# Scattering source scores beside the placed edges, loads in quarters, and two places for node tiles

### Which function is being tuned?

```python
h = jnp.maximum(_layernorm(x, axis=-1), 0.0)
xl = h @ W_lin + b_lin
s_i, s_j = xl @ W_att[:hc], xl @ W_att[hc:]
alpha = s_i[row] + s_j[col] + b_att
alpha = jnp.where(alpha >= 0, alpha, 0.2 * alpha)
alpha = jnp.exp(alpha - segment_max(alpha, row)[row])
alpha = alpha / (segment_sum(alpha, row)[row] + 1e-16)
out = segment_sum(alpha[:, :, None] * xl.reshape(n, H, C)[row], col)
...
x = x + out
```

### What was edited?

The scatters of source scores move from `attend` into `place_edges`, one after each of the first 49 steps; their target rows are computed in `split_tables`. The loads of edge rows and of source scores go in quarters, and two small loads of neighbouring rows move from SP's queue to ACT's. In `node_stage`, where there are features to take in and the products are at most 32 wide, `tiles` and `p_in` get two places and the steps are written out. That holds for layer2, mid2, layer3, mid3 and last.

```diff
 def place_edges
-            with pool.Fori(0, STEPS) as i:
-                for g in range(2):
...
+            for i in range(NT):
+                scatter(i, 0)
+                scatter(i, 1)
+                nc.gpsimd.indirect_dma_start(k["si_start"], bass.IndirectOffsetOnAxis(ap=start[:, i:i + 1], axis=0),
+                                             score[:, i, 0:NH], None).then_inc(filled, 16)
+            with pool.Fori(NT, STEPS) as i:
+                scatter(i, 0)
+                scatter(i, 1)
+            pool.wait_ge(filled, 16 * NT)
 def node_stage
+    made_w = max([width for _, width, _ in products], default=0)
+    two = 2 if feat and made_w <= D3 else 1
-        tiles = tb("tiles", [P, NG, P]) if feat else None
+        tiles = tb("tiles", [P, two, NG, P]) if feat else None
-        p_in = s.enter_context(nc.psum_tensor(tag + "_p_in", [P, NG + 1, P], fp32))
+        p_in = [s.enter_context(nc.psum_tensor(f"{tag}_p_in{n}", [P, NG + 1, P], fp32)) for n in range(two)]
-        p_made = s.enter_context(nc.psum_tensor(tag + "_p_made", [P, 2, NG + 1, P], fp32))
+        p_made = s.enter_context(nc.psum_tensor(tag + "_p_made", [P, 2, NG + 1, P if two == 1 else D3], fp32))
...
+            if two == 2:
+                for i in range(NS - 1):
+                    step(i)
+            else:
+                with engine.Fori(0, NS - 1) as i:
+                    step(i)
...
-                    pe.wait_ge(ahead, i * n_ahead + n_ahead)
+                    if two == 1:
+                        pe.wait_ge(ahead, i * n_ahead + n_ahead)
+                    else:
+                        pe.wait_ge(ahead, i * n_ahead)
...
-            pe.sem_inc(fed, 1)
+            pe.sem_inc(fed, two)
...
-                    dve.wait_ge(fed, i + 2)
+                    dve.wait_ge(fed, i + (two + 1))
 def split_tables
+            nc.gpsimd.iota(node[:], [[P, NT]], base=EP, channel_multiplier=1).then_inc(counted, 1)
...
+            v.tensor_tensor(start[:], k["offset"][:, 0, :], f1[:, 1], ALU.add)
 def attend
-            sp.dma_start(ed[:], by_span).then_inc(loaded, 16)
-            sp.wait_ge(reset, 1)
-
-            sp.dma_start(edge[1:KC, 0:1], by_span[0:KC - 1, SPAN - 1, 0:1], allow_slow_non_contiguous=True).then_inc(loaded, 16)
-            sp.dma_start(edge[0:KC - 1, 1:2], by_span[1:KC, 0, 0:1], allow_slow_non_contiguous=True).then_inc(loaded, 16)
-            sp.wait_ge(filled, 16 * (NT + 1))
+            for n in range(4):
+                a = slice(n * SPAN // 4, (n + 1) * SPAN // 4)
+                sp.dma_start(ed[:, a, :], by_span[:, a, :]).then_inc(loaded, 16)
             sp.wait_ge(spare, 1)
-            sp.dma_start(si, k["si_start"][0:EP, :].rearrange("(c e) f -> c e f", c=KC)).then_inc(si_loaded, 16)
-            sp.wait_ge(si_loaded, 16)
+            by_start = k["si_start"][0:EP, :].rearrange("(c e) f -> c e f", c=KC)
+            for n in range(4):
+                a = slice(n * SPAN // 4, (n + 1) * SPAN // 4)
+                sp.dma_start(si[:, a, :], by_start[:, a, :]).then_inc(si_loaded, 16)
+            sp.wait_ge(si_loaded, 64)
...
-            for t in range(NT):
-                nc.gpsimd.indirect_dma_start(k["si_start"], bass.IndirectOffsetOnAxis(ap=start[:, t:t + 1], axis=0),
-                                             score[:, t, 0:NH], None).then_inc(filled, 16)
...
+            act.wait_ge(reset, 1)
+
+            act.dma_start(edge[1:KC, 0:1], by_span[0:KC - 1, SPAN - 1, 0:1], allow_slow_non_contiguous=True).then_inc(loaded, 16)
+            act.dma_start(edge[0:KC - 1, 1:2], by_span[1:KC, 0, 0:1], allow_slow_non_contiguous=True).then_inc(loaded, 16)
```

More of the change, by code:

```diff
@@ L315, in count_keys, with place_edges @@
     return {"raw": raw, "klo": klo, "khi": khi, "iota_b": iota_b, "above_b": above_b}
-def place_edges(nc, k, key, sj_parts):
+def place_edges(nc, k, key, sj_parts, score, start):
     iota_b, klo, khi, raw, above_b = (key[n] for n in ("iota_b", "klo", "khi", "raw", "above_b"))
@@ L353, in place_edges @@
                        "looked", "weighed", "summed"))
-        sent, mulled, drawn_up, placed, rowed, scat0, scat1, passed, ready = s.enter_context(semaphores(
-            nc, "sent", "mulled", "drawn_up", "placed", "rowed", "scat0", "scat1", "passed", "ready"))
+        sent, mulled, drawn_up, placed, rowed, scat0, scat1, filled, passed, ready = s.enter_context(semaphores(
+            nc, "sent", "mulled", "drawn_up", "placed", "rowed", "scat0", "scat1", "filled", "passed", "ready"))
         scattered = (scat0, scat1)
@@ L593, in _, with scatter @@
                 pool.dma_start(k["credit"][g:g + 1, :], k["gate"][:, 0:2]).then_inc(scattered[g], 16)
-            with pool.Fori(0, STEPS) as i:
-                for g in range(2):
[L596 to L607, removed]
+            def scatter(i, g):
+                pool.wait_ge(rowed, i * 2 + (g + 1))
+                pool.wait_ge(placed, i * 2 + (g + 1))
+                pool.wait_ge(summed, i * 4 + (2 * g + 2))
+                pool.wait_ge(drawn_up, i * 2 + (g + 1))
+                pool.sem_inc(passed, 1)
+                for u in range(U):
+                    nc.gpsimd.indirect_dma_start(
+                        k["edges"], bass.IndirectOffsetOnAxis(ap=place[:, g, u:u + 1], axis=0),
+                        row[:, g, u, :], None).then_inc(scattered[g], 16)
+            for i in range(NT):
[7 more added lines that the diff above has]
+            pool.wait_ge(filled, 16 * NT)
             for g in range(2):
@@ L646, in over_steps, with step @@
         def over_steps(engine, first, rest):
-            for part in first:
-                part(0)
-            with engine.Fori(0, NS - 1) as i:
+            def step(i):
                 for n in range(max(len(first), len(rest))):
@@ L655, in over_steps, with place_of @@
                         part(i + 1)
+            for part in first:
+                part(0)
+            if two == 2:
[4 more added lines that the diff above has]
+                    step(i)
             for part in rest:
                 part(NS - 1)
+        def place_of(i):
+            return i % 2 if two == 2 else 0
         def columns(i):
-            return tiles[0:feat].rearrange("p t d -> p (t d)"), acc[0:feat, bass.ds(i * (NG * P), NG * P)]
+            return tiles[0:feat, place_of(i)].rearrange("p t d -> p (t d)"), acc[0:feat, bass.ds(i * (NG * P), NG * P)]
         if feat and norm:
@@ L666, in _, with stage @@
             def _(pool):
-                with pool.Fori(0, NS) as i:
+                def stage(i):
                     pool.wait_ge(fed, i + 1)
@@ L672, in _ @@
                     nc.gpsimd.tensor_copy(*columns(i)).then_inc(staged, 1)
+                if two == 2:
+                    for i in range(NS):
+                        stage(i)
+                else:
+                    with pool.Fori(0, NS) as i:
+                        stage(i)
         @block.scalar
@@ L722, in feed @@
                         if weight is None:
-                            last = nc.tensor.transpose(p_in[:, u, 0:feat], tiles[0:feat, u, :], ident[0:feat, 0:feat])
+                            last = nc.tensor.transpose(p_in[place_of(i)][:, u, 0:feat], tiles[0:feat, place_of(i), u, :], ident[0:feat, 0:feat])
                         else:
-                            last = nc.tensor.matmul(p_in[:, u, 0:landed], tiles[0:feat, u, :], weight, start=True, stop=True)
+                            last = nc.tensor.matmul(p_in[place_of(i)][:, u, 0:landed], tiles[0:feat, place_of(i), u, :], weight, start=True, stop=True)
                     last.then_inc(fed, 1)
@@ L759, in ready @@
                 if feat:
-                    dve.wait_ge(fed, i + 2)
+                    dve.wait_ge(fed, i + (two + 1))
                 for op in land:
-                    op(v, at(i), p_in[:, 0:NG, 0:landed]).then_inc(ahead, 1)
+                    op(v, at(i), p_in[place_of(i)][:, 0:NG, 0:landed]).then_inc(ahead, 1)
                     c += 1
@@ L1821, in _, with split_tables @@
             nc.vector.tensor_tensor(k["batt_all"][:], k["batt_all"][:], pa[:, 1, :], ALU.add)
-def split_tables(nc, k, score, sj_parts):
+def split_tables(nc, k, score, sj_parts, start):
     X, H, arena, count, dinv = (k[n] for n in ("X", "H", "arena", "count", "dinv"))
@@ L1834, in split_tables @@
         alone = s.enter_context(nc.sbuf_tensor("sp_alone", [P, NT], fp32))
-        stored, rooted, rounded, left, rounded2, steps = s.enter_context(semaphores(
-            nc, "stored", "rooted", "rounded", "left", "rounded2", "steps"))
+        node = s.enter_context(nc.sbuf_tensor("sp_node", [P, NT], i32))
+        f1 = s.enter_context(nc.sbuf_tensor("sp_f1", [P, 2, NT], fp32))
+        stored, rooted, rounded, left, rounded2, counted, steps = s.enter_context(semaphores(
+            nc, "stored", "rooted", "rounded", "left", "rounded2", "counted", "steps"))
         block = s.enter_context(nc.Block())
@@ L1848, in _ @@
             sp.wait_ge(stored, 16)
```

(49 more changed lines are left out.)

### Where does the old version spend its time?

How to read it: one execution, slowest core, us unless ns; L and a number is a source line. 1 busy time by engine, 2 the same in 40 slices (tenths; PEclk the granted TensorE clock), 3 DMA queues, 4 the chain that set the end, 5 groups by cost and what they waited for, 6 DMA issues and landing times. The chain is left out here.

```text
span 6460.3 us, 147365 instructions
## 1 busy us (share of the span) xinstructions
PE 5031.0 (78%) x38886; PEld 3405.3 (53%) x38887; DVE 3612.6 (56%) x7749; ACT 3119.3 (48%) x7884; POOL 2806.2 (43%) x2743
## 2 busy tenths in 40 slices
PE   6669999997038999999788667777667998996675
PEld 3468888886015555555576444444444554544232
DVE  9778888886776666666566666666662001002001
ACT  7679999997004444444476566666651001001000
POOL 0047777776406777777300577777760000000000
PEclk9889999998558899999898888888878998997988
DMA  1010000000103333333464555555545655656886
GB/s 45 2 3 3 3 3 3 3 3 14 23 0 104 106 106 106 107 107 106 127 167 130 135 139 139 140 140 140 140 122 182 196 174 180 196 167 244 290 333 218
DMA packets 580921, 734.23 MB, mean 114 GB/s; under 512 B 117132, under 2 KB 495958, under 8 KB 580470
## 3 DMA queue, kind: packets, MB, share of 16 engines
q1 hardware_dynamic: 494098, 611.49, 29.7%
q0 software_dynamic: 86720, 121.68, 8.2%
HBM read 469.18 MB, written 263.67 MB: 113 GB/s over the span
## 5 line engine op out<-in xcount | busy, mean ns | idle before, releaser
L1377 POOL DMA_INDIRECT ag_got<-table,ag_slot x880 | 920.8, 1046 | 316.6 <-issue 275.5
L605 POOL DMA_INDIRECT edges_by_src<-place_row,place_place x880 | 897.9, 1020 | 327.2 <-issue 304.3
L972 POOL DMA_INDIRECT messages_by_dst<-send_msg,send_slot x880 | 868.3, 987 | 328.5 <-issue 270.6
L996 PE MATMUL send_got<-arena,send_hot 128*128 x5280 | 710.0, 236 | 103.4 <-DVE send_hot L1083 54.0
L996 PEld LDWEIGHTS send_got<-arena,send_hot 128*128 128x128 bf16 x5280 | 511.1, 97 | 348.8 <-issue 178.9
L1350 ACT ACTIVATE ag_piece<-ag_sums 128x392 f16<-128x392 f32 x1100 | 489.9, 505 | 297.0 <-PE ag_sums L1408 295.7
L943 ACT ACTIVATE send_piece<-send_sums 128x392 f16<-128x392 f32 x660 | 291.6, 496 | 656.3 <-PE send_sums L1013 646.7
L1394 PE MATMUL ag_part<-ag_sel,ag_got 128*128 128x128 f32 x1760 | 364.3, 359 | 310.5 <-DMA ag_got<-table,ag_slot 296.6
L1394 PEld LDWEIGHTS ag_part<-ag_sel,ag_got 128*128 128x128 f32 x1760 | 341.7, 267 | 364.8 <-issue 343.7
L474 PE MATMUL look<-place_base,acc 128*128 128x49 f32 x3520 | 495.1, 281 | 10.8 <-ACT place_same L400 10.6
L474 PEld LDWEIGHTS look<-place_base,acc 128*128 128x128 f32 x3520 | 476.6, 191 | 19.7 <-ACT place_same L400 16.4
(11 more groups left out here) (416 smaller groups left out, 10428.0 us busy)
## 6 DMA issues: line engine op xcount, KB each, us to landing
adjacency<-ag_piece SPq DMA_DIRECT2D x1100, 98.0 KB
ag2a_panel<-adjacency SPq DMA_DIRECT2D x106, 784.0 KB, 4.2
ag2b_panel<-adjacency SPq DMA_DIRECT2D x106, 784.0 KB, 4.3
ag3a_panel<-adjacency SPq DMA_DIRECT2D x106, 784.0 KB, 5.9
ag3b_panel<-adjacency SPq DMA_DIRECT2D x106, 784.0 KB, 6.0
adjacency<-send_piece SPq DMA_DIRECT2D x661, 98.0 KB, 1.7
col_got<-messages_by_dst SPq DMA_DIRECT2D x110, 528.0 KB, 4.0
edges_by_src<-place_row,place_place POOLq DMA_INDIRECT x880
```

Source lines behind the costliest of these rows:

```text
L605: nc.gpsimd.indirect_dma_start(k["edges"], bass.IndirectOffsetOnAxis(ap=place[:, g, u:u + 1], axis=0), row[:, g, u, :], None).then_inc(sca ...
L972: nc.gpsimd.indirect_dma_start(k["msgs"], bass.IndirectOffsetOnAxis(ap=slot[:, g, u:u + 1], axis=0), msg[:, g, u, :], None).then_inc(scatt ...
L996: last = nc.tensor.matmul(got[q][:, u, :], hot[:, q, n, u, :], arena[:, m, bass.ds(at[u] + n, 1), :].rearrange("p t d -> p (t d)"), start= ...
L1377: nc.gpsimd.indirect_dma_start(got[:, g, u, :], None, table, bass.IndirectOffsetOnAxis(ap=slot[:, g, u:u + 1], axis=0)).then_inc(arrived[g ...
```

### How long did it take before?

| | us |
|---|---|
| time, median of 3 runs | 6454.22 (6448.55 to 6457.07) |
| profiled execution, its own time | 6462.16 |
| its span | 6460.3 |
| PE busy in the span | 5031.0 |
| DVE busy | 3612.6 |
| ACT busy | 3119.3 |
| POOL busy | 2806.2 |

### Faster or slower?

The kernel now needs 0.83% less time.

The changed kernel takes 6398.43 us (median of 4 runs, 6393.58 to 6408.85) against 6452.15 us (4 runs on the same chip): ratio 0.9917, 95% interval 0.9905 to 0.9930, 53.7 us faster. The profiled execution spans 6396.8 us, against 6460.3 us before; the one before was slower than each of its four timed runs (6462.16 against at most 6457.07 us), so differences by stage add up to more than 53.7 us.

What follows compares the result with a forecast made beforehand. GpSimd was to limit the placing stage, and TensorE the narrow node stage. From 6454 us, minus 88 (node stages), minus 25 (softmax), plus 1 (addresses), plus 35 (placing) gave 6377, stated as 6380 us; range 6345 to 6420, 8 times in 10.

Steps and rivals of the forecast that it cites:

- Mid2 and last win 22 us each, mid3 10 us: Node stages: a second place runs the next product under VectorE's work; 22 us each, 10 in narrow mid3, where TensorE stays limit.
- Layer3 wins 22 us, layer2 12 us: Node stages: VectorE's waits for products vanish except each first step's, winning 22 us in layer3 and 12 us in layer2.
- GpSimd becomes the limit of the placing stage; 35 us lost: Placing stage: a seventeenth scatter in 49 steps makes GpSimd need 22.4 us a step; with later waits, 35 us lost.
- The rival: Placing stage: the added scatter delays landings VectorE awaits, paid twice in 49 steps, 130 us, about 6470 us; slower given 0.05.
- The softmax wins 19 us on the source scores and 6 us on the edge rows: Softmax: source-score loads start earlier, winning 19 us; two small loads on another queue overlap the large one, winning 6 us.
- The start addresses cost 1 us ahead of the placing stage: Splitting stage: computing the start addresses there costs 1 us.

### Why was the prediction right on the time, and where a term was off?

The main cause: in the node stages the second place for tiles and products (a second buffer of each, used in turn) lets TensorE compute the next products under VectorE's work. The five stages that have it (layer2, mid2, layer3, mid3 and last) shrank from 284.6 to 213.1 us. Alone, the new node stages took the kernel from 6458.28 to 6387.31 us. With one place, and the steps still written out, the kernel took 6466.95 us, as much as before or slightly more (ratio 1.0011); by the traces, one of each kernel, 61.0 of the 71.5 us belong to the second place and 10.5 to the written-out steps.

The forecast was 6380 us in a range of 6345 to 6420 us, and 6398.43 us was measured, against 6452.15 us before. Its steps, one by one:

- *Mid2 and last win 22 us each, mid3 10 us.* Measured 21.5, 21.2 and 10.6 us. In mid2 and last VectorE's three passes follow each other without a gap and a step takes 3.4 us, not 7.1; in mid3 TensorE stays the limit, as forecast: a step takes 3.0 us, of which VectorE's three passes are 1.2 us.
- *Layer3 wins 22 us, layer2 12 us.* This is the step that was mis-sized: 9.5 and 8.7 us were measured, so that the node stages won 71.5 us, not 88. In layer2 the forecast left one seventh of VectorE's 14.5 us of wait for the first step, but that step alone had 7.7 us of it, and 7.1 us are left there; the other six steps wait no more. In layer3 all of VectorE's wait for the first product was counted as won, 26.1 us but for one step. But there TensorE also transposes the normalised rows and makes a second product from them, in a fixed order; both wait for ScalarE, which waits for VectorE's scales. The trace before showed the bound: these three jobs took TensorE 8.3 us of a step of 10.8 us, and 22 us over seven steps would have needed a step of 7.7 us. After the change VectorE still waited 13.5 us for the first product, and 12.5 instead of 8.6 us for the second (7.6 us of it in the last step): the two waits together fell from 34.7 to 26.0 us, by 8.7 us, about what the stage won. A wait was taken for free time of the engine waited for, while that engine had other work in line. How much of the rest is the order on TensorE, how much ScalarE's turn, and how much TensorE's low clock (a step's second product took 1.85 us at a granted clock of 0.96 and 3.20 us at 0.50) was not tried.
- *GpSimd becomes the limit of the placing stage; 35 us lost.* Measured 38.3 us. GpSimd's busy time and issue fill 199.6 of 200 us, and with the extra scatter alone left out of the written-out steps the stage is at 1200.8 us again, against 1239.6 us with it. The forecast's 35 us were 0.71 us a step (0.65 us for the slot, the rest for waits); 38.8 us in 49 steps are 0.79. One part was counted too low: the scatter of source scores takes 1.12 us at the median, where the forecast took 1.02 us, the mean of those of edge rows. The rival, that VectorE's waits for landed rows make each step pay the scatter twice (130 us), did not come: these waits rose from 11.0 to 72.4 us over the stage, by more than the 38.3 us that the stage lost. The Trainium skill, in "DMA: Bandwidth & Descriptors", section "SWDGE vs HWDGE vs iDMA", says that a DMA issued from GpSimd has its descriptors computed by GpSimd's own cores; the trace agrees in that each scatter holds the engine for about 1 us, though it moves only 2 or 4 KB.
- *The softmax wins 19 us on the source scores and 6 us on the edge rows.* Measured 28.3 us for the stage: VectorE's wait of 21.66 us for the source scores went altogether, where 2 us of it were to remain, and that for the edge rows fell from 26.48 to 20.92 us. The second gain hangs on the first: with the scatters put back into the softmax, VectorE's wait for the edge rows was again 4.6 us shorter than before, but the stage gained only 1.8 us, as the wait for the source scores grew by 3.4 us in exchange. Whether the quarters or the other queue for the two small loads shortened the wait for the edge rows was not tried apart. The Trainium skill says in "DMA: Bandwidth & Descriptors", section "Issuing engines are not separate DMA queues", that DMAs of all engines run on the same 16 DMA engines, and that another issuing engine saves only issue time. The trace agrees as far as it goes: the second small load took 20.05 us to issue on SP's queue behind the large load, and still 15.33 us on ScalarE's; what the queue alone saved no run shows.
- *The start addresses cost 1 us ahead of the placing stage.* No run resolves it: the first scatter started at 391.6 us before and 393.2 us after, and between 389.9 and 394.1 us in the other kernels.

The prediction never set two of its own terms against each other: moving the scatters costs 38.8 us in the placing stage (1200.8 to 1239.6 us) and wins 26.2 us in the softmax (229.3 to 203.1 us). Without the scatter in the placing stage, the kernel with everything else changed took 6386.64 us (ratio 0.9885, 0.9868 to 0.9902), against a ratio of 0.9917 (0.9905 to 0.9930) with it. With the measured gains and losses of these stages the forecast's sum would have been 6454 - 71.5 - 28.3 + 38.3 = 6393 us; the rest to 6398.43 us is within what stages of unchanged code move from trace to trace (up to 7.8 us). So the node stages, counted 16.5 us too high, are the one large miss; the 3.3 us that the softmax won beyond its forecast and the 3.3 us that the placing stage lost beyond its own cancelled by luck.

### What carries over to other kernels?

Two places pay where two engines hand a buffer to and fro and the engine waited for has nothing else in line: there the step falls to the longer of the two works. Where it has other jobs in a fixed order, size the gain by its whole order of work, not by the wait of the other engine. Read the first step's wait by itself, as it stays and can be half of the sum (7.7 of 14.5 us in layer2). And before work is moved under a long stage, add up the busy time and issue of the engine that will do it: a stage in which two engines are both at 97% (here ScalarE with 193.9 of 200 us busy, and GpSimd with 149.7 us busy and 147 times 0.30 us of issue) has no room for a seventeenth instruction beside sixteen.

### What did the runs show of the hardware?

- TensorE's granted clock in last was higher after the change. The windows with their clock (us, then busy and instructions of PE, PEld, DVE, ACT and POOL, the clock, DMA) are, before:

```profile
6408.00:6452.00 44.00, 20.86 (x95) 19.22 (x93) 19.84 (x19) 5.70 (x6) 0.00 (x0) 0.67 0.22 63
```

  and after:

```profile
6365.00:6387.00 22.00, 13.99 (x98) 13.02 (x98) 18.45 (x17) 5.49 (x6) 0.00 (x0) 0.92 0.33 97
```

  The mean clock went from 0.67 to 0.92 of 2.4 GHz, and the median product there from 421 to 275 ns. VectorE sets the step there: 14 products took 3.33 us in layer3 at a granted clock of 0.50, about VectorE's 3.38 us a step in last, so by that estimate the higher clock won little beside the overlap; no run tried it. In the windows read of layer3 the clock stayed low (0.61 after, 0.63 before).
- In the placing stage a scatter of 128 rows of 16 bytes held GpSimd longer than one of 128 rows of 32 bytes: 1.12 us against 0.96 us, both medians. In the softmax stage before, the same 16-byte scatter took 0.96 us at the median and up to 7.22 us. Why was not tried.
